# First-layer expert weights held as one run of 256 columns instead of three rows of 86

**Profile.** The page is one execution under the profiler, slowest core; times in us unless marked ns, Lnnn a source line. Parts: engine busy times, 40 slices in busy tenths (PEclk is TensorE's granted clock), DMA queues, the critical chain, the costliest instruction groups (busy, mean ns, idle before and its releaser), DMA issues.

```text
span 470.7 us, 11259 instructions
## 1 busy us (share of the span) xinstructions
PE 412.0 (88%) x3049; PEld 355.2 (75%) x3071; DVE 407.2 (86%) x1807; ACT 318.4 (68%) x860; POOL 313.1 (67%) x336
## 2 busy tenths in 40 slices
PE   5989999999999999989988999999999999997000
PEld 5567877877778777777668989999999999997000
DVE  4646799989999999998898889989999999999955
ACT  3699888898888988869664775565657575653000
POOL 2311238877788777876576856777777777677772
PEclk9999999999999999999999999999999999999555
DMA  8635675974455744527511346766877787766422
GB/s 244 234 127 202 206 209 155 298 238 153 140 165 209 235 153 140 184 78 228 150 40 36 102 116 148 197 169 152 222 186 190 201 210 179 197 170 177 120 73 67
DMA packets 86402, 78.83 MB, mean 167 GB/s; under 512 B 13971, under 2 KB 71747, under 8 KB 85062
## 3 DMA queue, kind: packets, MB, share of 16 engines
q1 hardware_dynamic: 77574, 60.99, 44.2%
q0 software_dynamic: 8192, 16.86, 12.6%
q10 hardware_dynamic: 576, 0.26, 0.2%
HBM read 44.44 MB, written 33.65 MB: 166 GB/s over the span
## 4 chain that ended last, share of the span: by engine, by line
DVE 43%; PE 36%; issue 9%; ACT 5%; POOL 3%; DMA 1%; DVEq 1%; ACTq 0%; POOLq 0%; SPq 0%
PE bank L1056 13%; PE bank L1036 12%; DVE bn L1120 5%; DVE prob L1136 4%; PE bank L1023 3%; DVE no_edge L1114 3%; POOL yy L654 3%; DVE z L1149 2%; DVE y L1410 2%; DVE mv L1125 2%; DVE x_sb L1161 2%; DVE row_out L1178 2%; DVE top_no L1290 2%; PE bank L1050 2%; DVE w_cur L1376 2%
## 5 line engine op out<-in xcount | busy, mean ns | idle before, releaser
L598 POOL DMA_INDIRECT expert_bins<-row_out,slots x128 | 131.3, 1026 | 56.1 <-issue 23.2
L654 POOL DMA_INDIRECT yy<-expert_results,slots x128 | 125.6, 981 | 40.3 <-issue 19.5
L803 ACT ACTIVATE hidT<-bank,b_cols 128x128 f32<-128x128 f32 x316 | 86.8, 389 | 38.0 <-PE bank L1036 29.1
L1056 PE MATMUL bank<-w_sb,hidT 128*128 x632 | 79.4, 279 | 0.1
L1036 PE MATMUL bank<-xgT,w_cur 128*128 128x128 f32 x632 | 77.8, 276 | 1.0 <-issue 0.8
L1036 PEld LDWEIGHTS bank<-xgT,w_cur 128*128 128x128 f32 x632 | 73.7, 192 | 1.7 <-issue 1.7
L904 PEld LDWEIGHTS bank<-vh,probT 128*128 128x128 f32 x512 | 63.3, 192 | 14.5 <-issue 13.9
L1056 PEld LDWEIGHTS bank<-w_sb,hidT 128*128 128x128 f32 x632 | 73.7, 192 | 0.4 <-issue 0.2
L896 PE MATMUL bank<-featT,qT 128*128 128x512 f32 x128 | 65.3, 592 | 1.3
L904 PE MATMUL bank<-vh,probT 128*128 128x128 f32 x512 | 65.4, 276 | 0.4 <-ACT probT L686 0.4
L695 ACT ACTIVATE prob<-prob,row_min 128x512 f32<-128x512 f32 x64 | 46.1, 720 | 22.7 <-DVE row_min L1136 22.7
(11 more groups left out here) (155 smaller groups left out, 723.7 us busy)
## 6 DMA issues: line engine op xcount, KB each, us to landing
adj_sb<-in_adj_dram SPq DMA_DIRECT2D x16, 1024.0 KB, 6.3
expert_bins<-xg SPq DMA_DIRECT2D x10, 1032.0 KB, 8.9
expert_results<-y SPq DMA_DIRECT2D x78, 128.0 KB
xg<-expert_bins SPq DMA_DIRECT2D x38, 258.0 KB, 3.6
x_sb<-in_x_dram SPq DMA_DIRECT2D x16, 256.0 KB
out_dram<-x_sb SPq DMA_DIRECT2D x15, 256.0 KB, 2.9
expert_bins<-row_out,slots POOLq DMA_INDIRECT x128
yy<-expert_results,slots POOLq DMA_INDIRECT x128, 2.6
```

The lines of the kernel that those rows point to most:

```text
L598: nc.gpsimd.indirect_dma_start(bins[u], bass.IndirectOffsetOnAxis(ap=slots[:, g, i, j:j + 1], axis=0), row_out[:, r, j, i, :], None).then_ ...
L654: nc.gpsimd.indirect_dma_start(yy[:, b, i, j * D:(j + 1) * D], None, results[0:rows, :], bass.IndirectOffsetOnAxis(ap=slots[:, g, i, j:j + 1],
L803: r = nc.scalar.activation(hidT[:, t % NB, c * P:(c + 1) * P], hidden_of(t, c), ACT.Relu, bias=b1_cols[:, bass.ds(e * FC + c, 1)])
L1056: m2 = mm(out_psum(t), hidT[:, t % NB, c * P:(c + 1) * P], w2_sb[:, bass.ds((e * FC + c) * D, D)], start=False, stop=(t == batch(b)[-1] an ...
```

**Timings so far.**

| | before |
|---|---|
| median of 3 runs | 473.17 us (472.01 to 474.07) |
| profiled execution: time / span | 472.28 us / 470.7 us |
| TensorE matmul busy | 412.0 us (88%) |
| VectorE busy | 407.2 us (86%) |
| ScalarE busy | 318.4 us (68%) |
| GpSimd busy | 313.1 us (67%) |
| first to last weights copy starts | 245.1 to 425.3 us |
| TensorE busy from 435 us on | 0 us |

**Computes.**

```python
gate_logits = x @ gate_w + gate_b
topk_vals, topk_idx = jax.lax.top_k(gate_logits, 2)
topk_w = softmax(topk_vals)
h = relu(einsum('bsh,ehf->bsef', x, w1) + b1)           # w1: 16 experts x 128 x 256
expert_out = einsum('bsef,efh->bseh', h, w2) + b2
moe = sum(topk_w[..., None] * take_along_axis(expert_out, topk_idx), axis=2)
out = x + layernorm(x + moe) * gamma + beta
```

**Modification.** The resident first weights and the ring lose their padding: a partition's 256 columns of an expert lie in one run, in source and in destination. The load becomes one DMA instead of three, the memset of the padding goes, and the copy a tile moves 256 elements a partition instead of 258. The counts to which the scatters and gathers are held stay as they were.

```diff
-    W1_ROWS, W1_ROW, W1_PITCH = 3, 86, 88
-    FP = W1_ROWS * W1_ROW
...
-        w1_cur = sb("w1_cur", [P, WS, FP])
-        w1_all = sb("w1_all", [P, E, W1_ROWS, W1_PITCH])
+        w1_cur = sb("w1_cur", [P, WS, F])
+        w1_all = sb("w1_all", [P, E, F])
...
-        LATE = 4 + W1_ROWS
+        LATE = 5
...
-                    sp.wait_ge(s_w1_pad, 1)
-                    for c in range(W1_ROWS):
-                        f0, f1 = c * W1_ROW, min((c + 1) * W1_ROW, F)
-                        sp.dma_start(w1_all[:, :, c, 0:f1 - f0],
-                                     w1[:, :, f0:f1].rearrange("e p f -> p e f")).then_inc(s_late, 16)
+                    sp.dma_start(w1_all[:, :, :], w1.rearrange("e p f -> p e f")).then_inc(s_late, 16)
...
                 wait_for(dve, s_mm1, (t - WS) // 2 + 1)
-                V.tensor_copy(w1_cur[:, t % WS, :],
-                              w1_all[:, bass.ds(e, 1), :, 0:W1_ROW].rearrange("p a c f -> p (a c) f")).then_inc(s_w1, 1)
+                V.tensor_copy(w1_cur[:, t % WS, :], w1_all[:, bass.ds(e, 1), :].rearrange("p a f -> p (a f)")).then_inc(s_w1, 1)
...
-            V.memset(w1_all[:, :, W1_ROWS - 1, W1_ROW - (FP - F):W1_ROW], 0.0).then_inc(s_w1_pad, 1)
```

More of the change, by code:

```diff
@@ L216, in graph_attention_and_routed_experts @@
         s_mm1, s_hr = sem("hidden_done"), sem("hidden_relu_made")
-        s_w1, s_w1_pad = sem("expert_w1_copied"), sem("w1_pad_cleared")
+        s_w1 = sem("expert_w1_copied")
         s_mm2, s_y = sem("expert_out_done"), sem("expert_out_made")
```

**Outcome.** The kernel now needs 2.4% more time.

The changed kernel takes 484.11 us (482.28 to 485.66, 9 runs) against 471.99 us (471.34 to 474.07, 10 runs) of the kernel before, taken together with it. The ratio is 1.0245, 95% interval 1.0224 to 1.0266: slower by 12.1 us between the medians, 11.6 us by the ratio. The profiled execution took 482.17 us, its span is 480.4 us against 470.7 us, so the two traces show 9.7 us of it.

What follows compares the result with a forecast made beforehand. The prediction took GpSimd's gathers to set the end: 473.2 - 1.5 (earlier start) + 4 (held gathers) = 475.7 us, range 471.0 to 481.0; chances 0.16 faster by over 0.5%, 0.36 within, 0.48 slower.

Steps and rivals of the forecast that it cites:

- GpSimd sets the end, not TensorE: End of the tile stage: 128 gathers fill 165.9 us without slack; VectorE or TensorE time saved after 297 us buys nothing.
- The copy falls from 408 ns to an estimated 0.27 us: VectorE weight copies: dense 256 columns run at twice the rate, about 0.13 us less each, 21 us over 158 copies.
- Faster early copies start the gathers 1.5 us sooner: Before the first gather: eight copies in the chain at 272.76 us and a few near them get quicker, gaining 1.5 us.
- The copies hold gathers for 3 to 9 us, taken as 4: Gather stretch: fast copies, four a batch, cover about a fifth of the time and block some 110 gathers, adding 4 us.
- the low end: Gather stretch: the 3 us end of the hold estimate, a gather that meets one copy waiting 0.13 us on average.
- The time before, 473.2 us: Whole kernel: the unchanged kernel's time, 473.2 us, from which the forecast sum started.
- The strongest other way, short copies that hardly hold a gather, 471.5 us: Gather stretch: short SBUF touches mean hardly any holds, only the earlier start remains, 471.5 us; no chance of its own given.

**Why the prediction was right about the mechanism and wrong about the size.**

The change makes the kernel slower by 12.1 us (484.11 against 471.99 us, ratio 1.0245, interval 1.0224 to 1.0266). The forecast was 475.7 us. The main cause: the dense copy of the weights runs at about twice the rate, and a row of four such copies on VectorE keeps GpSimd's indirect gather from going on until the row has ended. The gathers' busy time rises from 125.6 to 136.9 us, and they are a stream without slack that sets the end. Changing only the pitch of the rows in the kernel before from 88 to 86, so that the source is dense, gave the whole loss (484.04 us); with the changed kernel's copies cut to one column from tile 44 on, one run took 471.7 us; with the same dense copies set singly behind operations that read PSUM the time was 473.55 us, and with the row of four kept but put behind those operations 478.02 us.

- **GpSimd sets the end, not TensorE.** The prediction read this from the gathers' busy and idle time, 165.9 us, that fill the stretch from the first gather to the end of the last. Right: VectorE lost 17.9 us of work and the kernel got no faster, and 8 gathers more in the tail, at 1.25 us each, are 10.0 us of a span that grew by 9.7. TensorE is not far behind, though: with the slow copies of the kernel before set singly, TensorE waited 6.1 us for weights, and the gathers, which are held to counts of its products, stood idle for 45.0 instead of 40.3 us (478.67 us).
- **The copy falls from 408 ns to an estimated 0.27 us.** Right: 287 ns. The estimate took a dense pass over 2048 columns in the graph stage, 1.22 us, to run at twice the rate of the slow copy. The two durations do not show that factor by themselves (0.60 against 1.58 ns a column, with a fixed part in each); with 142 ns for a copy of one column taken off, the columns of the slow copy take an estimated 266 ns and those of the dense one 142 ns. The Trainium skill, page "VectorE: DVE Perf Modes", section "What auto-detection actually checks", gives the condition for this mode as one source and a destination in SBUF whose outermost dimensions longer than one are both even or equal. The trace agrees: three rows at pitch 88 into one run of 258 took 408 ns, and at pitch 86, where the rows join, 288 ns.
- **Faster early copies start the gathers 1.5 us sooner.** Wrong: 0.4 us. The lead was there eight scatters ahead of the first gather (1.8 us), but the prediction did not reckon with the scatters, which run on the same GpSimd beside the same copies: three of these eight were held up to the end of a row of copies, the longest by 1.1 us in all, and most of the lead was gone. In all the scatters' busy time grew from 131.3 to 137.1 us. With the dense copies set singly the first gather started 1.7 us earlier than in the kernel before (295.2 for 296.9 us).
- **The copies hold gathers for 3 to 9 us, taken as 4.** This is the step that failed; the direction was right, the size was not: the gathers' busy time grew by 11.3 us. Two things were missing. First, the estimate gave each gather one moment at which it can be held, near its start, as it had read from one gather of the kernel before, which began 0.1 us into a VectorE pass of 0.68 us and took 1.41 us. The trace of the changed kernel shows a second, 0.12 us before its end: 15 gathers were held at the first, 12 at the second. Second, the low end supposed that a gather waits for one copy (0.13 us on average), and the 4 us taken leaned on it. The 27 held gathers waited until the whole row was over (26 rows of four, one of two), 0.52 us each, 13.9 us together; holds by other operations fell by 2.6 us (from 5.3 to 2.7), which leaves the 11.3 us. With both moments and only the whole row counted, the prediction's own numbers (rows of copies cover a fifth of the time, 0.4 us for a whole row) would have given an estimated 2 x 0.2 x 0.4 us = 0.16 us a gather, 17 us over 105 gathers: above the measured 13.9 us, and far from 4. The time before, 473.2 us from three runs, was also 1.2 us above the 471.99 us measured beside the changed kernel.
- **The strongest other way, short copies that hardly hold a gather, 471.5 us.** It did not come, but it was half true: a gather that starts during a dense copy standing alone is 17 ns longer on average, one that starts during a row of four 0.48 us.

On the mechanism the Trainium skill, page "SBUF — State Buffer", section "Who interferes with whom", says that VectorE in a mode with two ports and GpSimd share one pair of ports, and that the one which comes second is blocked fully for the whole instruction of the first. The trace agrees for VectorE ahead of GpSimd, and shows the block lasting over a row of four instructions, and of eight for a scatter (2.58 us instead of 0.96). For GpSimd ahead of VectorE it does not show a block for a whole gather: gathers of 0.94 us fill three quarters of the time, yet the median copy takes 285 ns, the 113 that overlap a gather as well as the 45 that do not, so a gather needs the ports for a small part of its time only.

What stays open: the same row of four copies placed behind the four y operations of a batch instead of ahead of them took 478.02 us. Its gathers were held less often (18 times for 27), and no run shows why. Nor does a run show why one operation that reads PSUM between two copies is enough to let a gather through.

**What to carry to other kernels.**

Before making a VectorE operation faster, ask which engine the faster form will hold and whether that engine has slack; here 18 us of VectorE work saved cost 12 us, because the only stream without slack was GpSimd's. If the fast form is wanted, do not put such copies in a row: with the row of four moved behind the operations that read PSUM the price was 5.7 us, with one such operation between every two copies 1.6 us, for 12.1 us at first. And when a hold is priced, take its length from the whole row, and look at all moments at which the held instruction can be stopped.

**What the runs showed of the hardware that was not expected.**

- In the changed kernel rows of copies hold an indirect gather of 0.94 us at one of two moments, an estimated 0.12 us after its start or 0.12 us before its end: all 27 gathers held so end either 0.81 or 0.12 us behind the row.
- Dense copies with no other operation between them hold as one: a row of four held a gather for up to 0.74 us, a row of eight a scatter for 1.6 us; dense copies of 0.28 us that each stand behind an operation reading PSUM hold a gather for 0.12 us at most.
- The hold also goes the other way, and mostly with single copies: 23 of the 158 dense copies take over 0.32 us when they are set singly, 2 when they stand in rows ahead of the y operations. One of these 2, of 0.41 us, stands in a row of four that spans the end of a gather (from 365.11 us), and yet this gather takes its 0.94 us: a row does not hold every gather that meets it. In this timeline of the dense copies set singly the copy takes 0.48 us instead of 0.28, and ends 0.11 us behind the gather that it met near its end:

```profile
386.13 0.94 POOL L648 DMA_INDIRECT yy<-expert_results,slots  x1 [0.30 <-PE bank L1050]
...
386.70 0.48 DVE L1370 COPY w_cur<-w_all 128x256 f32 x1
```
